# One range of target columns for each chunk of edges in the build of a GNN's adjacency matrix

## The edit

Each chunk of a group gets its own fixed range of the window's columns, by quarter: the first chunk columns 0 to 6, 6, 9 and 11, the second from column 0, 1, 2 and 4 to the window's end. The other columns are neither compared nor multiplied, and a joined first column takes one matmul, not two. (Input that does not fit the ranges goes to the general path.) The keys become tile + 25 x column, so that one table serves all quarters, and the counts lie column first in PSUM; ScalarE's copy reads them with a stride of 25 elements. One comparison (`tensor_tensor`) now makes one chunk of two neighbouring groups at once in all four quarters; before, it made both chunks of one group in the first two, and in the last two a `tensor_scalar` made each chunk alone. The ring of comparison buffers holds three pairs of groups. The diff, cut:

```diff
-RING = 7
+RING = 3
+HEADS = (6, 6, 9, 11)
+FROM = (1, 1, 2, 4)
...
-    NTP = NT + NT % 2
     assert KR == len(WINS) and QG % (2 * HG) == 0
     RESTS = [w - 1 for w in WINS]
-    KWS = [NTP + r * NT for r in RESTS]
-    KWP = max(KWS)
-    PAIRED = 2
-    IOS = [w * (2 if k < PAIRED else 1) for k, w in enumerate(KWS)]
+    KEYS = [((0, HEADS[k] + 1), (FROM[k] if k else 0, WINS[k])) for k in range(KR)]
+    KWS = [[(c1 - c0) * NT for c0, c1 in v] for v in KEYS]
+    assert HEADS[0] == RESTS[0] and all(FROM[k] <= HEADS[k] + 1 <= WINS[k] for k in range(KR))
...
+        OHW = -(-max(2 * sum(v) for v in KWS) // 64) * 64
...
+        TAB = XRf[:, c0:c0 + TW].bitcast(F16).rearrange("p (w c) -> p w c", c=2)
...
-        def key_pair(q, m):
-            return OHK[m // 2 % RING][:, 0:IOS[q]].rearrange("p (w c) -> p w c", c=2)
-
-        def key_hot(q, m):
-            return key_pair(q, m)[:, :, m % 2] if q < PAIRED else OHK[m % RING][:, 0:KWS[q]]
+        def key_pair(q, u, c):
+            o = 2 * KWS[q][0] * c
+            return OHK[u % RING][:, o:o + 2 * KWS[q][c]].rearrange("p (w g) -> p w g", g=2)
+
+        def key_hot(q, group, c, c0, c1):
+            at = KEYS[q][c][0]
+            return key_pair(q, group // 2, c)[:, (c0 - at) * NT:(c1 - at) * NT, group % 2]
+
+        STEP_OH = 2 + GC * HG
+
+        def sources_told(n):
+            return n // 2 * STEP_OH + (n % 2) * (HG + 2) + 1
+
+        def keys_told(u, c):
+            i = u % HG * GC + c
+            return u // HG * STEP_OH + i + 2 + (i > HG)
...
+                line(e.iota(iota_i[:, 0:TW], [[1, TW]], base=0, channel_multiplier=0))
+                line(e.iota(iota_i[:, TW:IOW], [[1, P]], base=0, channel_multiplier=0))
...
-                e.wait_ge(s_rowt, 6)
-                half = NT // 2 + 1
-                for t0, n in ((0, half), (half, NT - half)):
-                    z3 = iota_z[:, 0:n * RESTS[3]]
-                    line(e.iota(z3.rearrange("p (t d) -> p t d", t=n), [[WIN, n], [1, RESTS[3]]], base=1 + t0 * WIN,
-                                channel_multiplier=0))
-                    line.sync()
-                    line(e.tensor_copy(IOK[3][:, NTP + t0 * RESTS[3]:NTP + (t0 + n) * RESTS[3]], z3))
-                    line.sync()
-                line(e.iota(iota_z[:, 0:NTP], [[WIN, NTP]], base=0, channel_multiplier=0))
-                line.sync()
-                line(e.tensor_copy(IOK[3][:, 0:NTP], iota_z[:, 0:NTP]))
...
-                for k in range(3):
-                    numbers = iota_i[:, c0:c0 + KWS[k]]
-                    if k < PAIRED:
-                        numbers = numbers.rearrange("p (w o) -> p w o", o=1).broadcast_to([P, KWS[k], 2])
-                    line(e.tensor_copy(IOK[k], numbers))
-                    c0 += KWS[k]
-                line(e.tensor_copy(IOP, iota_i[:, c0:c0 + P]))
+                line(e.tensor_copy(TAB, iota_i[:, 0:TW].rearrange("p (w o) -> p w o", o=1).broadcast_to([P, TW, 2])))
+                line(e.tensor_copy(IOP, iota_i[:, TW:IOW]))
...
-                for k in range(KR):
-                    line(e.scalar_tensor_tensor(out=t3[:, k, :], in0=k3[:, k, :], scalar=float(WINS[k]), in1=t3[:, k, :],
-                                                op0=ALU.mult, op1=ALU.add))
+                line(e.scalar_tensor_tensor(out=til_f, in0=til_f, scalar=float(NT), in1=key_f, op0=ALU.mult, op1=ALU.add))
...
+                line(e.tensor_tensor(w[3], mid, first, ALU.subtract))
+                line.sync()
+                for k in range(KR):
+                    line(e.tensor_scalar(w[1][:, k:k + 1], w[3][:, k:k + 1], float(FROM[k] - 1), None, ALU.is_le))
+                    line(e.tensor_scalar(flags[:, k, 7:8], w[3][:, k:k + 1], float(HEADS[k]), None, ALU.is_gt))
...
+                        line(e.tensor_scalar(FD[0:1, 8:8 + 8 * HALVES], FDIF[0:1, 8:8 + 8 * HALVES], float(NT), None,
+                                             ALU.mult))
...
+                def one_hots(u, c):
+                    q, g = u * 2 // QG, u * 2 % QG
+                    k0, k1 = KEYS[q][c]
+                    e.tensor_tensor(key_pair(q, u, c), TAB[:, k0 * NT:k1 * NT, :],
+                                    KTH[q][:, c, g:g + 2].rearrange("p (o g) -> p o g", o=1)
+                                    .broadcast_to([P, KWS[q][c], 2]), ALU.is_equal).then_inc(s_oh, 1)
+
                 def half(n, between):
 
-                    q, h, n0 = n // (2 * QS), n % 2, n * HC
+                    h, n0 = n % 2, n * HC
                     if n == 2 * QS:
                         e.wait_ge(s_rowc, KR + 13)
                     for m in range(HC):
-                        free = n0 + m + 2 - (RING if q < PAIRED else 0)
-                        if m % 2 == 0 and free > 0:
-                            e.wait_ge(s_ohx, free)
-                        if m == 0:
+                        at = h * HC + m
+                        if at % 2 == 0:
+                            unit, c = n // 2 * HG + at // (2 * GC), at // 2 % GC
+                            if unit >= RING:
+                                e.wait_ge(s_ohx, (unit - RING + 1) * 2 * GC)
+                            if m == 0 and h == 0:
+                                if n:
+                                    e.wait_ge(s_ohx, n0 - HC)
+                                source_one_hots(n0, h)
+                            one_hots(unit, c)
+                        if m == 0 and h == 1:
+                            if n > 1:
+                                e.wait_ge(s_ohx, n0 - HC)
                             source_one_hots(n0, h)
-                        if q >= PAIRED:
-                            e.tensor_scalar(key_hot(q, n0 + m), IOK[q], KT[:, n0 + m:n0 + m + 1], None, ALU.is_equal)\
-                             .then_inc(s_oh, 1)
-                        elif m % 2 == 0:
-                            e.tensor_tensor(key_pair(q, n0 + m), IOK[q],
-                                            KTH[q][:, n0 + m - q * KTW:n0 + m + 2 - q * KTW].rearrange("p (o c) -> p o c", o=1)
-                                            .broadcast_to([P, KWS[q], 2]), ALU.is_equal).then_inc(s_oh, 2)
...
-                        rests = RESTS[q]
-                        before = RESTS[(group - 1) // QG]
-                        for c in range(GC):
-                            m = group * GC + c
+                        if g == 0:
+                            e.wait_ge(s_oh, sources_told(n))
+                        for c in range(1 if joined else GC):
                             lhs = OHP[h][:, :, g * GC + c]
-
-                            e.wait_ge(s_oh, n + 1 + m + 1)
+                            e.wait_ge(s_oh, keys_told(group // 2, c))
                             if joined:
-                                to = WPS[(group - 1) % BANKS][:, 0:before * NT].rearrange("p (t d) -> p t d", t=NT)
-                                mm = e.matmul(to[:, :, bass.ds(places[g], 1)].rearrange("p t o -> p (t o)"), lhs,
-                                              key_hot(q, m)[:, 0:NT], start=False, stop=True, skip_group_check=True)
-                                if c == GC - 1:
-                                    mm.then_inc(s_first, 1)
+                                e.matmul(WPS[(group - 1) % BANKS][:, bass.ds(places[g], NT)], lhs,
+                                         key_hot(q, group, 0, 0, 1), start=False, stop=True,
+                                         skip_group_check=True).then_inc(s_first, 1)
                             else:
-                                e.matmul(CPS[h][:, g * NT:(g + 1) * NT], lhs, key_hot(q, m)[:, 0:NT], start=(c == 0),
+                                e.matmul(CPS[h][:, g * NT:(g + 1) * NT], lhs, key_hot(q, group, c, 0, 1), start=(c == 0),
                                          stop=(c == GC - 1), skip_group_check=True)
                         if group >= BANKS:
                             e.wait_ge(s_mv, moved(group - BANKS + 1))
                         for c in range(GC):
-                            m = group * GC + c
-                            e.matmul(WPS[group % BANKS][:, 0:rests * NT], OHP[h][:, :, g * GC + c],
-                                     key_hot(q, m)[:, NTP:KWS[q]], start=(c == 0), stop=(c == GC - 1),
+                            c0, c1 = max(KEYS[q][c][0], 1), KEYS[q][c][1]
+                            e.wait_ge(s_oh, keys_told(group // 2, c))
+                            e.matmul(WPS[group % BANKS][:, (c0 - 1) * NT:(c1 - 1) * NT], OHP[h][:, :, g * GC + c],
+                                     key_hot(q, group, c, c0, c1), start=(c == 0), stop=(c == GC - 1),
                                      skip_group_check=True).then_inc(s_ohx, 1)
...
-                            e.copy(to, WPS[group % BANKS][0:PD, t0 * RESTS[q]:t1 * RESTS[q]]
-                                   .rearrange("p (t d) -> p t d", t=t1 - t0)).then_inc(s_mv, 1)
+                            e.copy(to, WPS[group % BANKS][0:PD, 0:RESTS[q] * NT]
```

(92 more changed lines are left out.)

14 lines of the change are left out of this document (2 added, 12 removed).

## The computation

```python
edge_index = jnp.stack([src, dst])          # 100000 edges, sorted by dst; 3125 nodes, 128 features
h = relu(layernorm(x)); x = x + L0(h, edge_index)   # GIN
h = relu(layernorm(x)); x = x + L1(h, edge_index)   # two GCN convolutions
h = relu(layernorm(x)); x = x + L2(h, edge_index)   # four GIN layers with batch norm
h = relu(layernorm(x)); x = x + L3(h, edge_index)   # MixHop
# each of them sums over edges:  aggr = segment_sum(x[src], dst, num_segments=3125)
```

## The kernel as it stood

| | us |
|---|---|
| median of 3 runs (lowest, highest) | 1209.3 (1205.87, 1209.38) |
| profiled execution, its span | 1203.78, 1202.1 |
| busy in the span: PE / DVE / ACT | 1119.6 / 671.5 / 444.5 |
| matmuls of the counts (L928), 784 of 128x150 to 128x500 | 192.2 busy |
| matmuls of the joined first columns (L917), 642 | 87.4 busy |
| ScalarE copies to `ADJ` (L964), 784 | 193.2 busy |

### One profiled run, no edit

How to read it: one execution, slowest core, us unless ns; L and a number is a source line. 1 busy time by engine, 2 the same in 40 slices (tenths; PEclk the granted TensorE clock), 3 DMA queues, 4 the chain that set the end, 5 groups by cost and what they waited for, 6 DMA issues and landing times.

```text
span 1202.1 us, 19388 instructions
## 1 busy us (share of the span) xinstructions
PE 1119.6 (93%) x6353; PEld 659.0 (55%) x6353; DVE 671.5 (56%) x1984; ACT 444.5 (37%) x1330; POOL 10.9 (1%) x36
## 2 busy tenths in 40 slices
PE   3778899999989999999898998996899999999997
PEld 3556666665554554545545545544555556544544
DVE  7999899994562235456366455365644325632211
ACT  4669988886561122211300201102421214811100
POOL 1000000000000000000000000000000000000000
PEclk9997999999989999999999998998899999999998
DMA  2100000002001013433224142399932314500001
GB/s 74 28 2 1 2 2 10 2 2 50 6 11 26 15 39 81 93 78 78 48 60 90 30 91 56 76 254 193 206 87 69 89 35 107 130 25 26 17 21 31
DMA packets 208276, 70.32 MB, mean 58 GB/s; under 512 B 180949, under 2 KB 207284, under 8 KB 208174
## 3 DMA queue, kind: packets, MB, share of 16 engines
q1 hardware_dynamic: 124702, 42.31, 16.4%
q10 hardware_dynamic: 83152, 25.52, 9.6%
q0 software_dynamic: 320, 1.22, 0.5%
HBM read 20.71 MB, written 28.26 MB: 41 GB/s over the span
## 4 chain that ended last, share of the span: by engine, by line
PE 81%; DVE 8%; DMA 4%; issue 2%; ACT 2%; ACTq 1%; DVEq 1%; SPq 0%
PE PS L1223 51%; PE PS L928 9%; PE PS L2728 4%; PE PS L917 2%; PE PS L1600 2%; PE PS L2216 2%; DMA di_d<-SM 2%; PE PS L893 2%; DVE HPb L792 2%; PE PS L2179 2%; PE PS L1718 1%; DVE HPb L789 1%; DVE HPb L737 1%; ACT ADJ L964 1%; DMA s_d<-SM 1%
## 5 line engine op out<-in xcount | busy, mean ns | idle before, releaser
L1223 PE MATMUL PS<-ADJ,HPb 125*128 125x500 bf16 (+2 forms) x2250 | 443.6, 353 | 0.0
L1223 PEld LDWEIGHTS PS<-ADJ,HPb 125*128 125x128 f16 x2250 | 219.1, 98 | 215.6 <-issue 21.9
L964 ACT CAST ADJ<-PS 126x72 f32 (+7 forms) x784 | 193.2, 315 | 44.3 <-PE PS L928 15.1
L1223 PE MATMUL PS<-ADJ,Zf 125*128 125x500 bf16 (+2 forms) x1050 | 202.1, 352 | 0.0
L928 PE MATMUL PS<-HPb 128*128 128x150 bf16 (+3 forms) x784 | 192.2, 350 | 4.3 <-ACT ADJ L964 3.1
L1223 PEld LDWEIGHTS PS<-ADJ,Zf 125*128 125x128 f16 x1050 | 102.4, 98 | 93.8 <-issue 1.3
L917 PEld LDWEIGHTS PS<-HPb 128*128 128x128 bf16 x642 | 85.2, 143 | 55.3 <-issue 31.0
L1910 DVE CUSTOM_DVE_ANT_0 HPb<-ADJ,HPb 125x625 bf16<-125x625 bf16 x125 | 101.4, 811 | 6.4 <-DMA HPb<-di_d 1.5
L917 PE MATMUL PS<-HPb 128*128 128x25 bf16 x642 | 87.4, 213 | 8.6 <-DVE HPb L792 7.1
L928 PEld LDWEIGHTS PS<-HPb 128*128 128x128 bf16 x784 | 85.6, 159 | 7.9 <-ACT ADJ L964 6.2
L2050 DVE BATCH_NORM_STATS2 WB<-PS 128x6 f32<-128x500 f32 (+2 forms) x28 | 17.6, 630 | 123.1 <-PE PS L2179 123.1
(11 more groups left out here) (363 smaller groups left out, 1112.8 us busy)
## 6 DMA issues: line engine op xcount, KB each, us to landing
adj_d<-ADJ ACTq DMA_DIRECT2D x25, 700.0 KB
HPb<-y_d SPq DMA_DIRECT2D x19, 187.5 KB, 2.8
HPb<-di_d SPq DMA_DIRECT2D x10, 250.0 KB, 3.3
adj_d<-ADJ ACTq DMA_DIRECT2D x25, 81.2 KB
ADJ<-in_x SPq DMA_DIRECT2D x1, 1562.5 KB
q_d<-HPb SPq DMA_DIRECT2D x25, 62.5 KB
HPb<-di_d SPq DMA_DIRECT2D x5, 305.2 KB
HPb<-s_d ACTq DMA_DIRECT2D x5, 250.0 KB, 3.8
```

Of the source, the lines that this page charges most:

```text
L964: e.copy(to, WPS[group % BANKS][0:PD, t0 * RESTS[q]:t1 * RESTS[q]] .rearrange("p (t d) -> p t d", t=t1 - t0)).then_inc(s_mv, 1)
L1223: mm = e.matmul(accs[q], H[0:PN, t, q, 0:P], cols, start=(t == 0 and (two or q == 0)), stop=(t == NT - 1 and (two or q == 1)), skip_group_ ...
```

## Measured

Run time went down by 1.1%.

The changed kernel took 1194.2 us (median of 4 runs, 1192.9 to 1196.0) against 1208.4 us before (1205.9 to 1209.4): a ratio of 0.9887, with an interval of 0.9865 to 0.9908. The profiled executions took 1194.61 and 1203.78 us, their spans are 1193.0 and 1202.1 us. (A fourth run of the kernel before, 1207.5 us, joined the three of the first table.) The medians of the kernel before lay between 1200.4 and 1208.4 us in different sets of runs, so every later ratio is to the kernel before in its own set.

A forecast was written before the change was run, and what follows sets the result against it. The build, about 250 of 1202 us, was taken as bounded by VectorE and TensorE in the fourth quarter, ScalarE in the second, VectorE in the first. Savings of about 8, about 5 and 0 to 2 us made about 13: 1196 us, range 1182 to 1208.

The forecast's parts named there:

- VectorE and TensorE full in the fourth quarter: Build, fourth quarter before the change: both engines busy without a gap, 30.00 of 30 us, with ScalarE close behind at 26.82.
- ScalarE take over: Build, fourth quarter: ScalarE becomes the limit at 4.3 to 4.5 us a half; in the third it meets VectorE near 4.0.
- The prediction's way to a slower kernel: ScalarE's strided PSUM reads make copies a sixth slower: some 20 us more against 13 less, 1216 us; slower given chance 0.08.
- VectorE's work in a half of the fourth quarter: Build, fourth quarter: comparisons with the source comparison, overlap taken off, fall from perhaps 4.7 to 4.2 us a half.
- The third quarter: Build: VectorE falls more, meeting ScalarE near 4.0 us; 0.7 us in 11 halves without layer-norm work, about 8 us saved.
- The fourth: Build, fourth quarter: 0.2 to 0.5 us saved in each of 14 halves, about 5 us.
- The second quarter: Build: filled by ScalarE, 27.32 of 30 us busy, so a saving of 0 to 2 us.
- the first: Build, first quarter: VectorE's, with 352 elements a group before and 350 after, so no saving.
- the preamble: Preamble: trades small operations, a change within 1 us.

## Review

### Why the prediction was right

**Main cause.** The matrix build became 11.2 us shorter, 248.6 to 237.4 us in the profiles, 4.6 us in its third quarter and 6.2 us in its fourth, because VectorE's comparisons and TensorE's matmuls both got shorter, until ScalarE's copies of the counts, which the change leaves as long as they were, became the limit. In the fourth quarter seven groups took 4.8 us before and take 4.3 us now: 14 copies in 3.97 us and a pause of 0.3 us. The forecast was 13 us and 1196 us; 1194.2 us was measured. The mechanism is the one forecast; that the total lies so near is in part luck, as the sizes below show.

**Who bounded the kernel before.** The prediction had VectorE and TensorE full in the fourth quarter. That is shown: in the kernel before, cutting TensorE's work alone took 0.7 us off that quarter, cutting VectorE's comparisons alone 1.1 us, and both together 4.9 us (66.6 to 61.6). In the third quarter VectorE was alone: TensorE's cut brought nothing (63.4 to 64.4 us), VectorE's 1.6 us. Putting TensorE's columns back in the changed kernel, as one wide matmul in each group, filled TensorE again and took the fourth quarter from 60.4 to 62.1 us and no further: a group's matmuls then take about 515 ns from start to start, where they took about 543 before, since the second of two 25-column matmuls in a row takes 62 ns and one behind a wide matmul 26.

**Who bounds it now.** The prediction had ScalarE take over. Shown from both sides. With 56 more copies on ScalarE in the last two quarters the build grew by 13.7 us, 0.245 us a copy, which is a copy's whole time (13.5 us for the 56 from start to start); with 56 more comparisons on VectorE, 12.6 us of work, it grew by 3.7 us. And with each column of the window compared and multiplied in one chunk only, VectorE went from 29.3 to 24.5 us busy of 30, and the quarters stayed at 58.8 and 60.3 us (that kernel leaves counts out).

**What each part of the change was worth.** The shorter ranges with the one joined matmul, built into the kernel before without the pairing, shortened the build by 6.5 us. Of the other 4.7 us 4.1 lie in the last two quarters and on VectorE's side: in that same kernel, with comparisons cut to 102 elements, the two quarters took 58.8 and 60.3 us, those of the changed kernel. What on that side saved them is open. Pairing the groups shortens VectorE's own work, from start to start, by 0.20 us a half in the third quarter and by 0.03 in the fourth, some 2.6 us in all by estimate. The rest may be the ring, 12 chunks deep in place of 7: without the change VectorE waited in it for TensorE once a half, 0.2 to 0.4 us. No run tried the ring alone. The extra 25-column matmul that the change removes is worth nothing alone (0.2 us in the build when put back in the changed kernel). The new layout cost nothing: the strided copies took 376 and 398 ns, before 374 and 395. The prediction's way to a slower kernel, copies a sixth slower, therefore did not come about. Its estimate of VectorE's work in a half of the fourth quarter, 4.7 us falling to 4.2, was right: from start to start the traces have 4.72 and 4.11 us.

**Where the sizes were off.** The third quarter was put at 8 us and gave 4.6. The term was 0.7 us in each of 11 halves down to 4.0, which takes the fourth quarter's 4.7 us a half for the third's. But the third ran at 4.4 to 4.5 before, and its 11 halves went to 4.03 on average, which was forecast right; its first three, of 4.6 to 5.0 us with the layer-norm work, stayed as they were, as forecast. So the saving was 0.4 a half. The fourth was put at 5 us and gave 6.2, from 4.8 to 4.3 us a half, the lower end of the 4.3 to 4.5 forecast for ScalarE. The two errors, 3.4 us too much and 1.2 too little, cancel in part, and that is luck. The second quarter, "0 to 2", gave 0.4; the first, "nothing", gave nothing; the preamble 0.2 us.

**What is left between the sum and the medians.** The medians lie 14.2 us apart, the build 11.2. In a second set the same two kernels lay 12.4 us apart (ratio 0.9895, 0.9867 to 0.9923), and what comes behind the build took 928.6 us before and 930.9 and 928.4 us after. In the profiles of the other versions, which change nothing there, it took 923 to 932 us. The difference is within what runs differ by; nothing behind the build was shown to gain.

**A better version.** Since the copies are the limit, making them smaller is what pays: with windows of 10, 15 and 18 columns in place of 11, 17 and 21, which these edges fit, the kernel took 1182.1 us where the changed kernel took 1189.5 us in the same set, and 0.9843 of the kernel before (0.9814 to 0.9872).

### What to carry to other kernels

Where two engines are full at once, cutting either alone shows next to nothing (0.7 and 1.1 us here) and cutting both shows several times that (4.9 us); the gain then ends at the third engine, and its own time for one round, counted from a stretch without gaps, with the pauses it makes itself (3.97 and 0.3 us here), is the best estimate of it. To learn which engine holds the pace, add a known amount of work to each in turn and compare what comes out at the end with what was put in: all of 13.5 us for the one that does, 3.7 of 12.6 for the one that only looks busier. Count what was put in from the start of one instruction to the start of the next; the means of single instructions make it too much (17.4 us for the 12.6). Read the pace of each stage from that stage, and not from the next one.

### What the runs showed of the hardware

A load of registers from memory by an engine's own queue stopped ScalarE for 0.30 to 0.37 us with eight registers and 0.82 us with sixteen. The profile has no row for it, and puts the gap down to the matmul whose semaphore came last.

How long a narrow matmul takes depends on the one ahead of it. In the fourth quarter a 25-column matmul took 62 ns to the start of the next one when it stood behind another of 25 columns, and 26 ns behind one of 325.

The record of the granted clock can lack its beginning. In the profile of the changed kernel's first set the clock stands at 0.50 from 88 to 136 us of the span. The record of the second set begins only at 136.8 us, and the window then reads 1.00 with no record behind it:

```profile
90.00:120.00 30.00, 25.47 (x149) 15.43 (x148) 24.32 (x68) 27.53 (x116) 0.00 (x0) 1.00 0.02 4
```

The matmuls show that both ran at the lower of the two levels there. Those of 250 columns, first set at 90 to 120 us, second set at 90 to 120 us, and second set at 138 to 145 us:

```profile
L923 PE MATMUL PS<-HPb 128*128 128x250 bf16 x49 | 19.6, 408 | 0.0
...
L923 PE MATMUL PS<-HPb 128*128 128x250 bf16 x50 | 20.0, 409 | 0.0
...
L923 PE MATMUL PS<-HPb 128*128 128x250 bf16 x6 | 1.7, 280 | 0.0
```

From the start of one to the start of the next they took 207 ns at 90 to 120 us in both profiles, 250 columns at 1.2 GHz, and 116 to 120 ns once the clock was at 2.4. So a stretch's clock is better read from matmuls of one shape than from the record alone.

The half clock cost the second quarter nothing that these runs show, because ScalarE, with 27.57 and 27.53 us of 30, set the pace. In the kernel before, with VectorE's comparisons of the later quarters cut, the clock was 0.89 in that window and the quarter took 61.2 us; with TensorE's work cut as well the clock was 0.50 and the quarter took 61.1 us. The Trainium skill ("TensorE: Matmul & The Clock Gate", "Part 1: The HAM clock gate (the "warmup" mystery)") describes a gate that grants the array half of its 2.4 GHz pulses by how busy it has been; the rows agree on the two levels, with 207 and 116 to 120 ns for the same matmul. What set the level here no run shows.
